# An adaLN block with linear attention and a butterfly FFN on one core: bias rows written by ScalarE and by DMA, last butterfly stage by DMA, last group in two halves, a new order

## The chip, the core and the metric

The kernel runs on one core of a Trainium2 chip. The metric is device microseconds of one launch; three runs of the kernel before took 138.93 to 139.29 us, their median is 139.12. The engines are TensorE (PE in the profile; its weight loads PEld), VectorE (DVE), ScalarE (ACT) and GpSimd (POOL); SyncE (SP) issues nearly all DMAs.

## What is computed

x is 4 batches of 1024 tokens with 128 features, float32. `mod` is six rows of 128 for each batch from silu(c) @ wmod.

```python
h = layernorm(x) * (1 + ca) + sa
q = elu(h @ Wq.T + bq) + 1;  k = elu(h @ Wk.T + bk) + 1;  v = h @ Wv.T + bv
kv = einsum('nshd,nshm->nhmd', k, v)                  # 16 heads of 8, per batch
z = 1 / einsum('nlhd,nhd->nlh', q, k.sum(axis=1) + 1e-6)
hs = einsum('nlhd,nhmd,nlh->nlhm', q, kv, z) @ Wd.T + bd + h
x = x + ga * (layernorm(hs) * gamma + beta)
h = layernorm(x) * (1 + cb) + sb
h = butterfly(h @ W_exp + b_exp, up_weights)          # 512 wide, 9 stages
h = butterfly(gelu(h + up_bias), down_weights)
x = x + gb * (h @ W_con + b_con + down_bias)
```

## The kernel before

The 4096 tokens are 8 groups (g = 0 to 7, two for each batch b) of 4 tiles of 128 tokens. The weights are folded first: the modulation goes into `wp[b]` (x-side weights of q, k, v), and both butterflies are built into two 128x512 matrices, `w_up` and `w_down`, the latter times gb for each batch (`w_down_g`, `gate_w_down(b)` on GpSimd). The program has no scheduler: each engine's queue is a list of calls at the end of its block, written by hand, and engines meet at semaphores. The two tables `TRANSPOSES` and `PRODUCTS` (L24, L29) say in which order the tiles through PSUM banks 0, 1 and bank 5 are made, so that `bank_for` and `bank5` know which reader to wait for.

For each group the queue of TensorE has `transposes1` (normalised x, L1176), two `qk_product` (q and k, L1187), `sums` (k transposed times the normalised x, L1199), then for a batch `kv_products` and `m_product` (L1236 to L1246), then `q_transposes` (L1279) and `attention` (L1287), `transposes3` (L1295), four `up(g, c)` (L1307, into banks 2 to 4) and four `down(g, c)` (L1325, summed in bank 6 or 7). ScalarE normalises (`norm1`, `norm2`, `norm3`), copies transposed tiles to SBUF (`save_n1T` and its like), makes elu's parts (`clamp`, `exps`) and the gelu of each up product. VectorE has the statistics, `phi`, the attention divisors, `attention_out`, `residual` and `final(g)`, which adds the down product in PSUM to x; SyncE stores the group after it. GpSimd takes the inverse roots (`scale1`, `scale2`, `scale3`), `divisor`, and the products with rows that are repeated on all partitions: `scale_r` (1+ca), `gated` (ga * gamma), `add_beta` (ga * beta).

What the change touches, as it stands before:
- **QKV biases**: three rows of one partition, `brow`, by DMA; `bias_one` adds 1; a matmul with a column of ones (`biases`, L1352) repeats them over the partitions in PSUM, ScalarE copies (`save_biases`) and `save_wp` adds them.
- **1+ca rows**: GpSimd repeats silu(c) (`silu_copies`), four pairs of matmuls (`ca_rows`, L1366) give the rows on all partitions, VectorE copies them (`save_ca`).
- **The other rows** (ga * gamma, ga * beta, gb, and the FFN bias times gb split into three bf16 parts): columns on GpSimd (`columns`), a transpose (`rows_transpose`), a copy, a DMA to DRAM and DMAs back, with each row repeated on 128 partitions for the first three (`rep`), and on 3 partitions for the bias (`fb_p`).
- **FFN bias**: the first product into the bank of a group is a bf16 matmul of ones with `fb_p` (L1321).
- **Butterfly stages 2 to 8**: each is loaded compactly to 2 to 128 partitions and spread over all 128 with a matmul by a 0/1 matrix (`spread`, L1252, `picked`), where VectorE multiplies the stages together (`product_low`, `product_top`).

## Time and profile before

| | us |
|---|---|
| median of three runs | 139.12 |
| the profiled execution, its own time | 140.0 |
| its span, first to last instruction | 138.0 |
| TensorE busy | 127.5 |
| ScalarE busy | 96.4 |
| GpSimd busy | 95.0 |
| VectorE busy | 94.6 |

The span is what the rows below divide; between it and the time of the same execution lie 2.0 us of launch and end. TensorE's busy time is a sum of modelled ends of matmuls that overlap in the pipeline, so the chain, whose pieces don't overlap, is the better price of one matmul. A float32 matmul stands in the trace as two instructions.

### The profile page before, as it was taken

Reading aid. Unit: us, or ns where it says so; the run is one execution under the profiler, and the core shown is the slowest. Engines: PE = TensorE matmul, PEld = TensorE weight load, DVE = VectorE, ACT = ScalarE, POOL = GpSimd, SP = SyncE. Lnnn points to the kernel's source line nnn. Section 1 sums busy time; section 2 is a strip of 40 time slices with the busy share of each in tenths; the row PEclk is TensorE's granted clock in tenths of the full one; section 3 lists DMA queues with packets and bytes.
Section 4 is the critical chain, followed back from the end, with each engine's and each line's share of the span. In section 5 each row is a group of like instructions: output and inputs, shape, how many; then the busy total and the mean of one; then the engine's idle time right before and its main releaser. Section 6 shows DMA issues by size and latency. Waiting matters only on the chain.

```text
span 138.0 us, 2492 instructions
## 1 busy us (share of the span) xinstructions
PE 127.5 (92%) x744; PEld 97.4 (71%) x744; DVE 94.6 (69%) x343; ACT 96.4 (70%) x194; POOL 95.0 (69%) x143
## 2 busy tenths in 40 slices
PE   0696899999999998998999999999999999999990
PEld 0472698788788697977488496695794848759390
DVE  4869794895999999868999989693967506200102
ACT  4123769888949958998798856978786896453610
POOL 7586588635878999398999999997995792700000
PEclk9999999999999999999999999999999999999999
DMA  4798013000610000000000200200013002020202
GB/s 129 217 300 237 15 12 86 5 0 3 196 36 0 5 0 2 0 0 0 5 0 0 76 0 0 83 0 0 2 43 113 0 0 76 0 81 0 76 0 76
DMA packets 7324, 6.46 MB, mean 47 GB/s; under 512 B 2654, under 2 KB 4876, under 8 KB 7312
## 3 DMA queue, kind: packets, MB, share of 16 engines
q1 hardware_dynamic: 7160, 6.18, 14.3%
...
## 4 chain that ended last, share of the span: by engine, by line
PE 79%; ACT 6%; DMA 4%; SPq 4%; issue 2%; DVE 1%; ACTq 0%
PE bank L1325 22%; PE bank L1307 20%; PE bank L1187 9%; DMA q<-in_L_attn_Wd_dram 4%; PE bank L1252 4%; PE bank L1287 4%; PE bank L1199 3%; SPq L339 2%; PE bank L1279 2%; PE bank L1295 2%; PE bank L1231 2%; PE bank L1176 2%; PE bank L1321 2%; ACT e L638 2%; PE bank L1366 1%
## 5 line engine op out<-in xcount | busy, mean ns | idle before, releaser
L1325 PE MATMUL bank<-w_down_g,act 128*128 128x128 f32 x256 | 32.0, 278 | 0.0
L1325 PEld LDWEIGHTS bank<-w_down_g,act 128*128 128x128 f32 x256 | 29.9, 192 | 2.3 <-issue 1.6
L1307 PE MATMUL bank<-h3T,w_up 128*128 128x512 f32 x64 | 29.3, 593 | 0.0
L694 ACT ACTIVATE act<-bank,b_up 128x512 f32<-128x512 f32 x32 | 21.3, 681 | 7.7 <-PE bank L1307 7.7
L968 DVE TENSOR_TENSOR x<-bank,x 128x512 f32<-128x512 f32 x8 | 5.5, 686 | 21.3 <-PE bank L1325 21.3
L1307 PEld LDWEIGHTS bank<-h3T,w_up 128*128 128x128 f32 x64 | 11.3, 191 | 10.0 <-issue 10.0
L675 ACT ACTIVATE n<-x,nb,rs 128x128 f32<-128x128 f32 x32 | 13.1, 484 | 2.4 <-POOL nb L466 2.4
L415 POOL TENSOR_TENSOR n<-n,rep 128x512 f32<-128x512 f32 x8 | 10.2, 1276 | 5.3 <-PE bank L1199 5.3
L663 ACT ACTIVATE nh<-hs,nb,rs 128x128 f32<-128x128 f32 x32 | 13.1, 487 | 0.5 <-POOL nb L458 0.5
L625 ACT ACTIVATE n<-x,nb,rs 128x128 f32<-128x128 f32 x28 | 11.6, 486 | 2.4 <-POOL nb L444 2.4
L463 POOL TENSOR_TENSOR rs<-ve,power 128x4 f32<-128x4 f32 x8 | 8.8, 1097 | 6.4 <-DVE ve L964 6.2
L1187 PE MATMUL bank<-wp,hT 128*128 128x256 f32 x48 | 12.8, 393 | 0.0
L897 DVE TENSOR_TENSOR qk<-e,bank 128x512 f32<-128x512 f32 x16 | 10.2, 680 | 2.6 <-ACT e L644 2.6
L638 ACT ACTIVATE e<-bank,one 128x512 f32<-128x512 f32 x16 | 10.7, 690 | 1.7 <-PE bank L1187 1.7
L433 POOL TENSOR_TENSOR nh<-nh,rep 128x512 f32<-128x512 f32 x8 | 10.2, 1274 | 2.5 <-ACT nh L663 2.5
L421 POOL TENSOR_TENSOR x<-x,rep 128x512 f32<-128x512 f32 x8 | 10.1, 1274 | 1.0 <-DMA rep<-rows_dram 1.0
L427 POOL TENSOR_TENSOR qz<-qk,ks_rep 128x512 f32<-128x512 f32 x8 | 10.1, 1278 | 0.4 <-DVE ks_rep L908 0.4
L684 ACT ACTIVATE h3T<-bank,sbc,cb 128x512 f32<-128x512 f32 x8 | 6.2, 777 | 5.7 <-PE bank L1295 5.7
L1187 PEld LDWEIGHTS bank<-wp,hT 128*128 128x128 f32 x48 | 8.7, 198 | 1.5 <-issue 0.4
L455 POOL TENSOR_TENSOR rs<-ve,power 128x4 f32<-128x4 f32 x8 | 8.8, 1096 | 1.3 <-DVE ve L947 1.1
L440 POOL TENSOR_TENSOR rs<-ve,power 128x8 f32<-128x8 f32 (+1 forms) x5 | 7.0, 1402 | 2.9 <-DVE ve L883 2.9
L1199 PEld LDWEIGHTS bank<-qk,n 128*128 128x128 f32 x64 | 8.2, 192 | 0.8 <-DVE qk L897 0.3
...
## 6 DMA issues: line engine op xcount, KB each, us to landing
x<-L_attn_input_tensor_dram SPq DMA_DIRECT2D x8, 256.0 KB, 5.2
out_dram<-x SPq DMA_DIRECT2D x8, 256.0 KB, 2.0
...
wmod_s<-in_L_wmod_dram SPq DMA_DIRECT2D x1, 256.0 KB, 3.5
q<-in_L_ffn_W_exp_dram SPq DMA_DIRECT2D x1, 256.0 KB, 2.9
wcon_s<-in_L_ffn_W_con_dram SPq DMA_DIRECT2D x1, 256.0 KB, 2.6
...
```

The source lines that it names most:

```text
L415: pool.tensor_tensor(tiles(n1, g), tiles(n1, g), per_tile(g // 2, 0), ALU.mult).then_inc(r_done, 1)
L433: pool.tensor_tensor(nh[:, g % 2, :, :], nh[:, g % 2, :, :], per_tile(g // 2, 1), ALU.mult).then_inc(gg_done, 1)
L625: ins = sc_e.activation(n1[:, s, :], x[:, s, :], ACT.Identity, bias=nb1[:, s:s + 1], scale=rs1[:, s:s + 1])
L638: sc_e.activation(e[:, i % 4, :], bank[2 + i % 3][:, :], ACT.Relu, bias=one[:, :], scale=-1.0).then_inc(below_done, 1)
L663: ins = sc_e.activation(nh[:, g % 2, t, :], hs[:, g % 2, t, :], ACT.Identity, bias=nb2[:, g % 2, t:t + 1], scale=rs2[:, g % 2, t:t + 1])
L675: ins = sc_e.activation(n3[:, g % 2, t, :], x[:, 4 * g + t, :], ACT.Identity, bias=nb3[:, g % 2, t:t + 1], scale=rs3[:, g % 2, t:t + 1])
L694: sc_e.activation(act[:, g % 2, c, :], bank[2 + u % 3][:, :], ACT.Gelu, bias=b_up[:, c:c + 1]).then_inc(gelu_done, 1)
L897: dve.tensor_tensor(qk[:, s:s + 2, :].rearrange("p t d -> p (t d)"), e[:, i % 4, :], bank[2 + i % 3][:, :], ALU.max).then_inc(phi_done, 1)
L1187: ins = pe.matmul(bank[2 + i % 3][:, t * 2 * D:(t + 1) * 2 * D], hT[g % 4][:, at:at + P], wp[:, b, 0:2 * D], start=True, stop=True)
L1199: ins = pe.matmul(bank[6][:, b * D:(b + 1) * D], n1[:, s, :], qk[:, s, D:2 * D], start=(k == 0 and t == 0), stop=(k == 1 and t == TILES - 1))
L1307: pe.matmul(bank[2 + u % 3][:, :], w_up[:, c, :], h3T[:, g % 2, :], start=True, stop=True).then_inc(up_mm, 1)
L1325: ins = pe.matmul(to[:, t * P:(t + 1) * P], act[:, g % 2, c, t * P:(t + 1) * P], w_down_g[:, g // 2, c, :], start=False, stop=(c == CH - 1 ...
```

## The change

- The FFN bias is a fifth row in the same DMA round trip (`rows_dram` has five rows now, 1+ca among them). `preset(g)` on ScalarE writes it, repeated for four tiles, into the PSUM bank of group g, and the down products of `down(g, 0)` add to it. The bf16 matmul is gone.
- The QKV biases are loaded by three DMAs straight to 128 partitions (`b_rep`); GpSimd adds 1 and scales. The matmul and the copy are gone.
- `ca_rows`, `save_ca` and `silu_copies` are gone; `scale_r(0)` waits for the rows from DRAM.
- Stage 8 of both butterflies comes by four DMAs of 64 partitions with 4 KB for each, the same 4 KB for all; `spread_top` is gone, `product_top` reads SBUF. The other stages are spread as before.
- The last group's down product goes to two banks, tiles 0 and 1 to bank 7, tiles 2 and 3 to bank 5, and `final_half`, `final_rest` and two stores of 128 KB finish it.
- x of groups 2 and 3 is loaded ahead of the second part of wmod, and all four queues are in a new order.

Cut to its core:

```diff
-TRANSPOSES = ("n0 w n1 n2 n3 r n4 n5 q0 q1 n6 d n7 b q2 q3 f0 q4 f1 q5 f2 q6 f3 q7 f4 f5 f6 f7").split()
+TRANSPOSES = ("n0 n1 w r n2 n3 n4 q0 q1 n5 n6 d b n7 q2 q3 f0 f1 q4 q5 f2 f3 q6 q7 f4 f5 f6 f7").split()
...
+            def top_weights(i, w):
+                n = 2 * HID
+                for h in range(2):
+                    sp.dma_start(raw[64 * h:64 * h + 64, i, n:2 * n],
+                                 bass.AP(tensor=w.tensor, offset=w.offset + (NS - 1) * n + h - 1,
+                                         ap=[[0, 64], [1, n]])).then_inc(top_in[i], 16)
...
             for i, v in enumerate((bq, bk, bv)):
-                sp.dma_start(brow[:, i, :], v.rearrange("(a d) -> a d", a=1)).then_inc(brow_in, 16)
-            load_x(1)
+                sp.dma_start(b_rep[:, i, :], bass.AP(tensor=v.tensor, offset=v.offset, ap=[[0, P], [1, D]])).then_inc(brep_in, 16)
+            for g in range(1, 4):
+                load_x(g)
...
             for b in range(B):
-                sp.dma_start(rep[:, b, 1:4, :], bass.AP(tensor=rows_dram, offset=b * D,
-                                                        ap=[[0, P], [B * D, 3], [1, D]])).then_inc(rep_in, 16)
+                sp.dma_start(rep[:, b, :, :], bass.AP(tensor=rows_dram, offset=b * D,
+                                                      ap=[[0, P], [B * D, 5], [1, D]])).then_inc(rep_in, 16)
...
             def scale_r(g):
                 pool.wait_ge(sum_mm, g + 1)
                 if g == 0:
-                    pool.wait_ge(rep0_ready, 1)
+                    pool.wait_ge(rep_in, 16 * B)
...
+                pool.tensor_scalar(b_rep[:, 0:2, :], b_rep[:, 0:2, :], 1.0, 1.0 / D, ALU.add, ALU.mult).then_inc(brep_ready, 1)
+                pool.tensor_scalar(b_rep[:, 2, :], b_rep[:, 2, :], 1.0 / D, None, ALU.mult).then_inc(brep_ready, 1)
...
+            def preset(g):
+                sc_e.wait_ge(rep_in, 16 * B)
+                if g == 0:
+                    sc_e.wait_ge(prod_step[1], NS - 3)
+                elif g != 2:
+                    sc_e.wait_ge(out_done, max(1, g - 1))
+                if g == GROUPS - 1:
+                    sc_e.wait_ge(hs_done, GROUPS)
+                    for h in range(2):
+                        ins = sc_e.copy(halves(h), rep[:, B - 1:B, 4, :].to_broadcast([P, 2, D]))
+                    ins.then_inc(preset_done, 1)
+                    return
+                sc_e.copy(bank[down_bank(g)][:, :].rearrange("p (t d) -> p t d", t=TILES),
+                          per_tile(g // 2, 4)).then_inc(preset_done, 1)
...
                 if c == 0:
                     pe.wait_ge(wdg_done, g // 2 + 1)
-                    pe.matmul(to[:, :], ones3[:, :], fb_p[:, g // 2:g // 2 + 1, :].to_broadcast([3, TILES, D]),
-                              start=True, stop=False, skip_group_check=True)
+                    pe.wait_ge(preset_done, g + 1)
                 pe.wait_ge(gelu_done, CH * g + c + 1)
                 for t in range(TILES):
+                    if g == GROUPS - 1:
+                        to = bank[(7, 5)[t // 2]]
                     ins = pe.matmul(to[:, t * P:(t + 1) * P], act[:, g % 2, c, t * P:(t + 1) * P],
                                     w_down_g[:, g // 2, c, :], start=False, stop=(c == CH - 1), skip_group_check=True)
+                    if g == GROUPS - 1 and c == CH - 1 and t == 1:
+                        ins.then_inc(half_mm, 1)
...
-            def spread_top(i):
-                spread(i, NS - 1, 0).then_inc(sel8_mm[i], 1)
```

The order at three places. First TensorE, from the transposes of the QKV weights (L1346) up to the butterfly spreads, before:

```order
L1346 MATMUL bank<-ident,q 128x128 x3
L1231 MATMUL bank<-wT,q 128x384
L1358 MATMUL bank<-sc,wmod_s 128x4 x4
L1352 MATMUL bank<-brow,ones_d 128x384
L1176 MATMUL bank<-ident,n 128x128 x4
L1381 MATMUL bank<-ident,q 128x128
L1231 MATMUL bank<-wT,q 128x384
L1374 MATMUL bank<-ident,q 128x128 x4
L1366 MATMUL bank<-wmod_s,rep 128x128 x4
L1187 MATMUL bank<-wp,hT 128x256 x2
L1176 MATMUL bank<-ident,n 128x128 x4
```

and now (L1352 is the same transpose, L1247 `input_weights`, L1193 `transposes1`, L1204 `qk_product`, L1359 `modulation2`, L1378 `rows_transpose`):

```order
L1352 MATMUL bank<-ident,q 128x128 x3
L1247 MATMUL bank<-wT,q 128x384
L1193 MATMUL bank<-ident,n 128x128 x8
L1204 MATMUL bank<-wp,hT 128x256 x4
L1359 MATMUL bank<-sc,wmod_s 128x4 x4
L1247 MATMUL bank<-wT,q 128x384
L1367 MATMUL bank<-ident,q 128x128 x4
L1204 MATMUL bank<-wp,hT 128x256 x4
L1378 MATMUL bank<-ident,colbuf 20x128
```

The products of q and k of group 0 come right behind the transposes of groups 0 and 1; the second half of the modulation and the transposes of W_exp are behind them, and the Wd transpose further down.

Second GpSimd, from the diagonal matrices `d_mat` to the first beta additions (L421), before:

```order
L492 TENSOR_SCALAR d_mat<-ident,dtmp 128x128 x4
L440 TENSOR_TENSOR rs<-ve,power 128x8
L442 TENSOR_TENSOR mr<-mv,rs 128x8
L444 TENSOR_SCALAR nb<-mr 128x8
L415 TENSOR_TENSOR n<-n,rep 128x512 x2
L427 TENSOR_TENSOR qz<-qk,ks_rep 128x512 x2
L415 TENSOR_TENSOR n<-n,rep 128x512
L421 TENSOR_TENSOR x<-x,rep 128x512 x3
```

and now, where L427 is `divisor` and L415 `scale_r`:

```order
L489 TENSOR_SCALAR d_mat<-ident,dtmp 128x128 x4
L440 TENSOR_TENSOR rs<-ve,power 128x8
L442 TENSOR_TENSOR mr<-mv,rs 128x8
L444 TENSOR_SCALAR nb<-mr 128x8
L440 TENSOR_TENSOR rs<-ve,power 128x8
L442 TENSOR_TENSOR mr<-mv,rs 128x8
L444 TENSOR_SCALAR nb<-mr 128x8
L427 TENSOR_TENSOR qz<-qk,ks_rep 128x512
L415 TENSOR_TENSOR n<-n,rep 128x512 x2
L427 TENSOR_TENSOR qz<-qk,ks_rep 128x512
L415 TENSOR_TENSOR n<-n,rep 128x512
L421 TENSOR_TENSOR x<-x,rep 128x512 x4
```

The two last `scale1` (L440 to L444, groups 4 and 5 and groups 6 and 7) stand behind the columns and diagonals, `divisor(0)` is ahead of the first `scale_r`, and there are four beta additions instead of three.

Third ScalarE near the end, from `norm3(6)` (L675 before) to the last gelus (L694), before:

```order
L675 ACTIVATE n<-x,nb,rs 128x128 x4
L694 ACTIVATE act<-bank,b_up 128x512 x2
L684 ACTIVATE h3T<-bank,sbc,cb 128x512
L675 ACTIVATE n<-x,nb,rs 128x128 x4
L694 ACTIVATE act<-bank,b_up 128x512 x3
L684 ACTIVATE h3T<-bank,sbc,cb 128x512
L694 ACTIVATE act<-bank,b_up 128x512 x5
```

and now, with `norm3` at L666, gelu at L685, `save_h3T` at L675 and `preset` at L701 and L698:

```order
L666 ACTIVATE n<-x,nb,rs 128x128 x4
L685 ACTIVATE act<-bank,b_up 128x512
L701 COPY bank<-rep 128x512
L685 ACTIVATE act<-bank,b_up 128x512 x2
L675 ACTIVATE h3T<-bank,sbc,cb 128x512
L685 ACTIVATE act<-bank,b_up 128x512 x2
L698 COPY bank<-rep 128x256 x2
L685 ACTIVATE act<-bank,b_up 128x512 x3
```

`preset(6)` stands behind the first gelu of group 6, and the two parts of `preset(7)` behind the first gelu of group 7.

## Rows read from the trace of the kernel before

**Rows 1.** The page, part 1: engine, busy us, share of the span, instructions.
```profile
PE 127.5 (92%) x744; PEld 97.4 (71%) x744; DVE 94.6 (69%) x343; ACT 96.4 (70%) x194; POOL 95.0 (69%) x143
```

**Rows 2.** The page, part 4: the chain that ended last, by engine.
```profile
PE 79%; ACT 6%; DMA 4%; SPq 4%; issue 2%; DVE 1%; ACTq 0%
```

**Rows 3.** Busy time by stretch: stretch, length, busy us (instructions) by engine, clock, DMA.
```profile
14.38:65.35 50.97, 49.85 (x308) 41.86 (x309) 42.54 (x144) 43.41 (x87) 38.46 (x55) 1.00 0.09 24
65.35:134.81 69.46, 69.44 (x413) 50.20 (x411) 40.57 (x141) 48.53 (x98) 46.95 (x61) 1.00 0.07 28
20.15:66.25 46.10, 44.98 (x288) 37.44 (x287) 38.54 (x111) 39.57 (x77) 34.72 (x45) 1.00 0.09 25
66.25:131.44 65.19, 65.19 (x382) 46.62 (x381) 39.69 (x139) 48.27 (x97) 46.32 (x61) 1.00 0.08 29
39.51:68.37 28.86, 27.90 (x179) 22.68 (x179) 25.63 (x80) 23.99 (x48) 25.13 (x28) 1.00 0.00 1
```

**Rows 4.** The chain in order of time: start us, length us, what.
```profile
16.85 1.71 PE bank L1366 x8
...
46.18 1.09 PE bank L1252 x2
...
69.23 0.32 PE bank L1321
...
83.48 0.22 PE bank L1245 x2
```

**Rows 5.** Timeline of TensorE and VectorE at the start: start, length, line, instructions.
```profile
7.98 1.71 PE L1358 MATMUL bank<-sc,wmod_s 128*128 128x4 f32 x8
9.62 1.64 PE L1352 MATMUL bank<-brow,ones_d 1*128 1x384 f32 x2
12.05 1.09 PE L1176 MATMUL bank<-ident,n 128*128 128x128 f32 x4 [0.79 <-DVE n L889]
...
18.35 1.33 PE L1187 MATMUL bank<-wp,hT 128*128 128x256 f32 x4
19.51 0.60 PE L1176 MATMUL bank<-ident,n 128*128 128x128 f32 x4
...
11.31 1.11 DVE L889 TENSOR_SCALAR n<-x,rs,nb 128x128 f32<-128x128 f32 x4
```

**Rows 6.** ScalarE's groups by line and shape: busy us, mean ns, idle before.
```profile
L625 ACT ACTIVATE n<-x,nb,rs 128x128 f32<-128x128 f32 x28 | 11.6, 486 | 2.4 <-POOL nb L444 2.4
...
L638 ACT ACTIVATE e<-bank,one 128x512 f32<-128x512 f32 x16 | 10.7, 690 | 1.7 <-PE bank L1187 1.7
...
L644 ACT ACTIVATE e<-e 128x1024 f32<-128x1024 f32 x8 | 8.5, 1061 | 0.2
...
L684 ACT ACTIVATE h3T<-bank,sbc,cb 128x512 f32<-128x512 f32 x8 | 6.2, 777 | 5.7 <-PE bank L1295 5.7
...
L657 ACT COPY qT<-bank 128x512 f32<-128x512 f32 x8 | 4.7, 582 | 3.0 <-PE bank L1279 2.8
```

**Rows 7.** Timeline of GpSimd.
```profile
28.70 1.27 POOL L415 TENSOR_TENSOR n<-n,rep 128x512 f32<-128x512 f32 x1 [2.22 <-PE bank L1199]
...
39.51 3.75 POOL L421 TENSOR_TENSOR x<-x,rep 128x512 f32<-128x512 f32 x3 [1.01 <-DMA rep<-rows_dram]
...
67.10 1.27 POOL L471 TENSOR_TENSOR w_down_g<-w_down,rep 128x512 f32<-128x512 f32 x1
```

**Rows 8.** ScalarE's copy of the rows (timeline), and the stretch of their broadcast.
```profile
32.06 0.24 ACT L722 COPY wmod_s<-bank 12x128 f32<-12x128 f32 x1
...
36.00:38.00 2.00, 2.00 (x12) 1.21 (x10) 1.90 (x5) 1.97 (x4) 1.33 (x2) 1.00 0.97 286
```

**Rows 9.** The last VectorE pass (timeline), and the stores (page, part 6).
```profile
134.83 0.69 DVE L968 TENSOR_TENSOR x<-bank,x 128x512 f32<-128x512 f32 x1 [6.83 <-PE bank L1325]
...
out_dram<-x SPq DMA_DIRECT2D x8, 256.0 KB, 2.0
```

More of the change, by code:

```diff
@@ L180, in adaln_block_kernel @@
         cols_in = sem("cols_in")
-        brow_in = sem("brow_in")
+        brep_in = sem("brep_in")
         raw_in = [sem(f"raw_in{i}") for i in range(2)]
+        top_in = [sem(f"top_in{i}") for i in range(2)]
         wexp_in = sem("wexp_in")
@@ L226, in adaln_block_kernel @@
         sel_mm = [sem(f"sel_mm{i}") for i in range(2)]
-        sel8_mm = [sem(f"sel8_mm{i}") for i in range(2)]
         prod_step = [sem(f"prod_step{i}") for i in range(2)]
@@ L346, in weights @@
                                      ap=[[8, P], [2 * HID, 2], [1, 8]])).then_inc(raw_in[i], 16)
-                for t in range(2, NS):
+                for t in range(2, NS - 1):
                     n = 4 * 2 ** t
@@ L604, in _ @@
             add_beta(6)
+            gate_w_down(2)
+            add_beta(7)
             scale2(6)
-            gate_w_down(2)
+            scale2(7)
             gated(6)
-            scale2(7)
+            gated(7)
             scale3(6)
-            gated(7)
-            add_beta(7)
             scale3(7)
@@ L819, in _ @@
             gelu(1, 0)
+            save_qT(4)
             gelu(1, 1)
+            save_m(2)
             gelu(1, 2)
+            gelu(1, 3)
             norm3(2)
-            gelu(1, 3)
+            preset(2)
             save_qT(5)
             save_h3T(2)
-            save_m(3)
+            norm3(3)
             gelu(2, 0)
+            save_h3T(3)
             gelu(2, 1)
             gelu(2, 2)
+            gelu(2, 3)
+            gelu(3, 0)
             norm2(4)
-            norm3(3)
-            gelu(2, 3)
+            norm2(5)
@@ L849, in _ @@
             gelu(4, 3)
+            norm2(6)
+            preset(5)
             norm2(7)
@@ L858, in _ @@
             gelu(6, 0)
+            preset(6)
             gelu(6, 1)
@@ L863, in _ @@
             gelu(7, 0)
+            preset(7)
             gelu(7, 1)
@@ L984, in pick @@
                 dve.wait_ge(id_ready, 1)
-                for t in range(3, NS):
+                for t in range(3, NS - 1):
                     k = 2 ** (9 - t)
@@ L1132, in _ @@
             divide(4)
[L1133 removed]
             save_kv(3)
+            divisors(5)
+            divide(5)
+            final(0)
             residual(2)
[L1136 to L1138 removed]
+            residual(3)
             attention_out(4)
+            divisors(6)
             stats2(4)
[L1141 to L1144 removed]
             final(1)
[L1146 removed]
             attention_out(5)
@@ L1525, in _ @@
             down(3, 1)
-            up(3, 2)
-            up(3, 3)
+            down(3, 2)
+            attention(6)
+            down(3, 3)
             transposes3(4)
-            down(3, 2)
             attention(7)
-            down(3, 3)
             transposes3(5)
```

481 lines of the change are left out of this document (215 added, 266 removed).

## The prediction

> **What bounds the kernel now.** I read the share of busy time first: TensorE is busy for 127.5 of 138.0 us, the other three for 94.6 to 96.4 [rows 1]. The chain of waits gives TensorE 79% of the span [rows 2]. The busy time by stretch then splits the kernel in two. From 65.35 us (`up(0, 0)`, the first product of the FFN) to 134.81 (the last down-product) TensorE is busy for 69.44 of 69.46 us while ScalarE has 20.9 us to spare: here each microsecond of TensorE work is one of time. From 14.38 to 65.35 TensorE is busy for 49.85 of 50.97 us, but ScalarE for 43.41. From 20.15 to 66.25 (the first gelu) ScalarE works 39.57 us, is idle for 6.53, and has two things to feed TensorE with: normalised, transposed tokens and the exponentials of q and k [rows 3]. The reader should see that the second stage has one limit, the first nearly two.
>
> **What leaves TensorE.** Eight bias products of 0.32 us each, 2.56 in all; two spreads of the last butterfly stage of 1.09 each, 2.18; the 1+ca rows, 1.71 [rows 4]. The product that repeats the QKV biases took 1.64 us at 9.62, before TensorE was the limit [rows 5]: it counts nothing in the sum. Of the three in the full stretch the total is 6.45 us.
>
> **What hides and what does not: the FFN stage.** All eight bias products lie after 65.35. Against them `m_product(2)` moves from before `up(0, 0)` to behind it, two products of 0.22 us each, like the one of `m_product(3)` in the rows [rows 4]: +0.44. Net gain of the stage 2.56 - 0.44 = 2.12 us. In place of each bias product ScalarE writes a 128x512 tile from SBUF to PSUM. The trace has no such write. The nearest rows are the copy of 128x512 from PSUM to SBUF, 0.58 us, and the pass over 128x1024 within SBUF, 1.06 or 0.53 for 512 columns [rows 6]; I take 0.58, with 0.53 to 0.78 as bounds (the upper is the activation with scale and bias). Seven of the eight fall into the stage: 4.1 us (3.7 to 5.5) of ScalarE's 16.9 idle us between 66.25 and 131.44 [rows 3]. The cover holds on average. It fails where a preset waits in ScalarE's queue for a late `final` and gelus stand behind it. I followed the one that looks worst: `preset(4)` waits for `final(2)`, which stands behind `residual(4)` on VectorE. From the end of `attention(5)` I count four VectorE passes of up to 0.69 [rows 9], a GpSimd product of 1.27 [rows 7] and, an estimate, 4.5 us for two sets of statistics and a scale: some 8.5 us. TensorE has 14 us of products to run (eight ups, seven downs, three sets of transposes) before it needs the gelu behind. `preset(7)` has the least room: TensorE reaches `down(7, 0)` 2.7 us after `up(6, 3)`, and gelu, gelu, preset take about 2.0. So nothing is charged there.
>
> **The first stage.** Here I walk the new order. TensorE no longer waits for Wd or makes 1+ca rows before `qk_product(0, 0)`; it waits for the normalised group 1 on VectorE, whose four passes ended at 12.42 before and should end at about 12.5 again (the order of the statistics around them hardly moves), and runs `transposes1(1)` and then qk_product(0, 0) at 13.6, against 18.35 before [rows 5]. At this time it runs at the lower of its two levels (1.2 and 2.4 GHz): the clock column reads 1.00 for every stretch [rows 3], but four transposes took 1.09 us at 12.05 and 0.60 at 19.51 [rows 5]. So the two products last 1.75 us each, up to 17.1, `modulation2` 1.71, up to 18.8, and `input_weights(1)` and `first_transposes` end near 20. ScalarE, behind them in `save_first`, is done with it at about 20.7. At that point it has finished clamps, exponentials and a transposed copy more than before at 20.15 (0.58, twice 0.69 and 1.06, less what they overlap: 2.9 us), but not the norms of groups 2 and 3 (eight of 0.49 less overlap: 3.3 us) [rows 6]. Small copies leave and join in equal amounts. Its remaining work up to the first gelu is thus 39.57 + 3.3 - 2.9 plus `preset(0)`, 0.58: 40.6 us. With no idle time it would reach gelu(0, 0) at 61.3; with all the 6.5 us of before at 67.8. I take half, 3.3 us, because TensorE has 2.2 us less to do there and runs ahead of ScalarE more often: 64.6 against 66.25, a gain of 1.6. So of 3.9 us taken from TensorE ahead of 65.35 only some 40% arrives.
>
> **The rows by DMA.** `scale_r(0)` on GpSimd now waits for the rows from DRAM; before, it ran at 28.70, and the first operation to wait for them was the beta addition at 39.51 [rows 7]. Gates are ready near 19.9 (they wait for modulation2), the five columns take GpSimd to 21.2, TensorE transposes them near 22, and ScalarE copies them at about 24.2, behind the norms and clamps of its queue. From that copy to the landed rows it was 32.06 to 39.51, 7.45 us [rows 7, 8]. Now 1 MB of last-stage weights stands in the DMA engines from about 21.5, which at the 286 GB/s of full engines [rows 8] is 3.7 us, so the small write lands perhaps 1.5 us later, and the rows are 1.31 MB instead of 0.79, 1.8 us more, partly under the issues: 34.5 us. SP's queue holds nothing else there. GpSimd then does what it did from 39.51 to 68.37, 25.1 us busy [rows 3], plus three scale_r, a divisor and a beta addition of 1.27 each [rows 7], 31.5 us (`scale3(1)` comes ahead for `scale2(2)`, of equal length), to the end of `gate_w_down(0)`, without which `down(0, 0)` can't start: 66.0. From there TensorE has 65.26 - 2.24 + 0.86 + 0.44 = 64.3 us of products left (69.55, where the first bias product ended [rows 4], to 134.81, less seven biases, plus `up(0, 3)` and m_product(2)): 130.3. ScalarE's count gives 134.81 - 1.6 - 2.1 = 131.1. The later one decides: 131.1, a gain of 3.7.
>
> **Smaller edits.** The end: last `final` over 256 columns instead of 512, half of 0.69 [rows 9], gains 0.34; its store of 128 KB for 256 KB, which landed in 2.0 us [rows 9], gains 0 to 0.6; together I take 0.6 (0.3 to 0.9). VectorE loses the 1+ca pass, 0.7 us, and one of six copies in `pick`, but the other five now stand behind the first statistics and delay the first weights by about 1.1 us; that is in the walk. Reading the last stage from SBUF instead of PSUM keeps 512 columns a pass and is costed at nothing (bounds -0.3 to +0.5 a pass, VectorE has idle time). b_rep on 128 partitions costs GpSimd about 1.3 us for 0.84, in front of the second scale, which is not ready until 8.8 anyway.
>
> **The sum.** 1.6 + 2.1 + 0.6 = 4.3 us off a span of 138.0. The profiled run took 140.0 and the median of the three is 139.12; I put the same 4.3 against the median: 134.8.
>
> **Rivals.** (B) *TensorE's work is all that counts*, with its stalls as they were. Before, from 14.38 on, it took 120.43 us, 2.2 of them because of the low clock up to 18.5 (half of 4.2). The new order is continuous from 12.5: 120.43 - 2.2, less the removed work at full rate, 2.56 + 2.18 + 0.89, plus 1.1 for modulation2 and the Wd transpose, which now lie inside, plus 3.0 for the low clock (half of 12.5 to 18.5): 116.7 us, an end at 129.2 for 134.81, with the tail 6.2 us: 132.9. For it speaks TensorE's 92%, against it ScalarE's 40.6 us. (C) *The removed time becomes waits*: ScalarE keeps all but 0.8 us of its idle time up to the first gelu, and each of seven presets delays a down-product by half its length, 0.29, 2.0 of the 2.1 us. With the tail of 0.6 the gain is 1.5: 137.6. This is also the case in which the change takes out what it says, but off the path. (D) *A late clock*: TensorE's start is thinner, with a gap of about 2 us before 12.5, and products stay at half rate 3 us longer; by 1.09 against 0.60 that costs about half of it, 1.5 us: 136.3. The Trainium skill, "TensorE: Matmul & The Clock Gate" (part 1, on what is happening), says the low rate is the default and that sustained activity releases it; by that rule the rise would come late, by the trace alone it comes at 18.5 as before, and the sum assumes the latter. (E) *Rows come late, slower*: the one mechanism is the chain gates, copy, DRAM, four 320 KB broadcasts, scale_r(0), and then 31.5 us of GpSimd. TensorE's end is the landing + 95.8, so it decides from a landing at 39.6 on (134.81 + 0.6 - 95.8), just where it was before; at 42 us the kernel is 2.4 us slower, 141.5. Against it speaks that the copy moves 8 us forward; for it the 1 MB ahead in the engines.
>
> **Chances.** Forecast 0.58 (own range 133.5 to 136.2), B 0.18, C 0.12, D 0.03, E 0.09. Least difference that a measurement of this kernel tells from none: 0.3%, 0.4 us. C's worst third, 0.04, is within it; E alone is beyond on the slow side, 0.09; the rest, 0.87, is faster. The range 132.2 to 138.0 leaves out E, the worst of C and the best of B, 0.18 together.
>
> **What would show it.** Right: no bias product between the downs, and 65.35 to the end shorter by about 2.1; first gelu between 63.5 and 65.5 with ScalarE over 90% busy from 20 to 64; presets of 0.53 to 0.6 us; rows landed before 36; qk_product(0, 0) near 13.6. Wrong: GpSimd or VectorE waiting for the rows past 39, a preset as the releaser of down-products, the first gelu at or after 66, or TensorE idle by more than 1 us after it.

## The result: slower, because the rows come late, and the profile after

The change takes 146.19 us (median of 4 runs, 145.91 to 146.51) against 139.03 for the kernel before on the same chip (4 runs, 138.77 to 139.29): ratio 1.052, 95% interval 1.049 to 1.055. Forecast was 134.8, a gain. The profiled execution took 146.11, its span is 144.4 (138.0 before). Some executions of a kernel are over 1.5% slower than its fastest, mostly at a lower mean clock of TensorE: all medians count them, the ratios leave them out.

The page's parts 1 and 4 of the kernel after, then its busy time by stretch:

```profile
PE 123.4 (85%) x722; PEld 96.6 (67%) x722; DVE 93.1 (64%) x342; ACT 99.7 (69%) x201; POOL 95.3 (66%) x134
...
PE 56%; DVE 15%; DMA 12%; issue 5%; POOL 4%; SPq 3%; ACT 3%; POOLq 0%; DVEq 0%
```
```profile
20.15:75.09 54.94, 47.65 (x289) 39.92 (x288) 43.17 (x139) 42.09 (x85) 39.36 (x49) 0.91 0.19 50
39.00:41.00 2.00, 2.00 (x15) 1.63 (x14) 0.00 (x0) 2.00 (x6) 2.00 (x2) 1.00 0.02 4
41.19:51.40 10.21, 6.86 (x29) 5.96 (x29) 7.44 (x21) 4.14 (x12) 8.96 (x9) 0.50 0.00 0
75.09:141.62 66.53, 66.52 (x410) 50.17 (x408) 39.15 (x137) 52.28 (x107) 46.09 (x58) 1.00 0.08 29
```

And of before, `up(0, 0)` in TensorE's timeline and the stage from there to the last down-product:

```profile
65.19 3.60 PE L1307 MATMUL bank<-h3T,w_up 128*128 128x512 f32 x8
...
65.19:134.80 69.61, 69.60 (x414) 50.35 (x412) 40.72 (x144) 48.53 (x98) 46.95 (x61) 1.00 0.07 28
```

To be read against [rows 1 to 3]. TensorE is busy only 4.1 us less, though some 8 us of products are gone [rows 4, 5]: from 41.19 on it worked 6.86 us at half the clock, and that work took about 3.4 us longer. Its share of the chain fell from 79% to 56%; VectorE and the DMA engines have 27% of it. The last row of after is the FFN stage from `up(0, 0)` to the last down-product: 66.5 us, TensorE never idle, against 69.6 before. The first stage lost ten. And a part of it ran at the lower clock, 0.50 of full speed (1.2 of 2.4 GHz) from 41.2 to 51.4 us, where before had no such stretch.

Timelines of TensorE, of SyncE's queue (DMA issues), GpSimd and VectorE of the kernel after:

```profile
12.87 1.09 PE L1193 MATMUL bank<-ident,n 128*128 128x128 f32 x4 [3.16 <-DVE n L897]
15.81 1.08 PE L1193 MATMUL bank<-ident,n 128*128 128x128 f32 x4 [1.85 <-DVE n L897]
16.69 3.62 PE L1204 MATMUL bank<-wp,hT 128*128 128x256 f32 x8
...
46.72 1.11 PE L1289 MATMUL bank<-ident,qn 128*128 128x128 f32 x4 [3.35 <-DVE qn L932]
...
75.09 1.02 PE L1317 MATMUL bank<-h3T,w_up 128*128 128x512 f32 x2
```
```profile
3.61 0.47 SPq L356 DMA_DIRECT2D b_rep<-in_L_attn_bv_dram  x1
4.12 1.38 SPq L330 DMA_DIRECT2D x<-L_attn_input_tensor_dram  x3
...
22.68 1.17 SPq L348 DMA_DIRECT2D raw<-_L_ffn_down_weights_dram  x2
23.89 1.23 SPq L348 DMA_DIRECT2D raw<-in_L_ffn_up_weights_dram  x2
...
26.30 0.33 SPq L375 DMA_DIRECT2D rows_dram<-wmod_s  x1
30.42 2.18 SPq L378 DMA_DIRECT2D rep<-rows_dram  x4
```
```profile
10.14 0.41 POOL L477 TENSOR_SCALAR b_rep<-b_rep 128x256 f32<-128x256 f32 x1 [3.46 <-DMA b_rep<-in_L_attn_bv_dram]
...
38.71 2.51 POOL L415 TENSOR_TENSOR n<-n,rep 128x512 f32<-128x512 f32 x2 [4.60 <-DMA rep<-rows_dram]
41.19 1.26 POOL L427 TENSOR_TENSOR qz<-qk,ks_rep 128x512 f32<-128x512 f32 x1
...
50.27 1.02 POOL L455 TENSOR_TENSOR rs<-ve,power 128x4 f32<-128x4 f32 x1 [1.25 <-DVE ve L955]
...
55.49 1.85 POOL L455 TENSOR_TENSOR rs<-ve,power 128x4 f32<-128x4 f32 x1 [2.47 <-DVE ve L955]
```
```profile
10.73 0.87 DVE L884 BATCH_NORM_STATS2 bn<-x 128x6 f32<-128x128 f32 x4 [4.67 <-DMA x<-L_attn_input_tensor_dram]
...
37.23 0.69 DVE L932 TENSOR_TENSOR qn<-qk,z 128x512 f32<-128x512 f32 x1
...
42.48 0.69 DVE L923 TENSOR_REDUCE den<-qz 128x64 f32<-128x512 f32 x1 [4.55 <-POOL qz L427]
...
44.86 1.81 DVE L932 TENSOR_TENSOR qn<-qk,z 128x512 f32<-128x512 f32 x1
```

Reading them in time order:

1. **Start.** The three `b_rep` loads (L356) and group 1 of x behind them are issued by 4.5 us, but GpSimd gets `b_rep` at 10.14 and VectorE x of group 1 at 10.73 (L884), after a wait of 4.67 us. The norms of groups 0 and 1 stand behind that, and TensorE waits 3.16 us, then 1.85, for them (L1193). `qk_product(0, 0)` (L1204) starts at 16.69, not at 13.6.
2. **Rows.** Written to DRAM from 26.30, broadcast from 30.42 (the write took 4.1 us), in SBUF at 38.6. GpSimd had waited 4.60 us for them.
3. **Behind the waiting instruction.** `scale_r(0)`, `(1)` take 2.51 us, then comes `divisor(1)` (L427) at 41.19, which doesn't need the rows. VectorE waited 4.55 us for it, TensorE 3.35 us for what VectorE makes of it (L1289, `q_transposes(1)`). Of these 3.35 us some 1.1 come from the last pass before: L932 took 1.81 us, beside GpSimd's beta additions, where the same pass for group 0 took 0.69 at 37.23.
4. `up(0, 0)` (L1317) starts at 75.09 against 65.19 before, 9.9 us later. The stage behind gives 3.1 back, the end 0.4: 9.9 - 3.1 - 0.4 = 6.4, the difference of the spans.

### The profile page after: what moved, and what is told of

It reads as the page before. It is cut to its first block, busy times and chain, and to the rows that moved or that the text cites. A ratio compares the mean times of both kernels' runs of the same rounds, so it can differ in the third digit from the quotient of the medians.

```text
span 144.4 us, 2446 instructions
## 1 busy us (share of the span) xinstructions
PE 123.4 (85%) x722; PEld 96.6 (67%) x722; DVE 93.1 (64%) x342; ACT 99.7 (69%) x201; POOL 95.3 (66%) x134
## 4 chain that ended last, share of the span: by engine, by line
PE 56%; DVE 15%; DMA 12%; issue 5%; POOL 4%; SPq 3%; ACT 3%; POOLq 0%; DVEq 0%
PE bank L1329 19%; PE bank L1317 19%; DMA rep<-rows_dram 5%; DMA x<-L_attn_input_tensor_dram 5%; PE bank L1297 4%; DVE qk L905 3%; DMA rows_dram<-wmod_s 3%; PE bank L1204 2%; PE bank L1305 2%; PE bank L1215 2%; PE bank L1289 2%; PE bank L1193 2%; DVE bn L884 2%; DVE qn L932 1%; POOL rs L455 1%
## 5 line engine op out<-in xcount | busy, mean ns | idle before, releaser
L1329 PEld LDWEIGHTS bank<-w_down_g,act 128*128 128x128 f32 x256 | 30.5, 192 | 3.8 <-issue 3.6
L1329 PE MATMUL bank<-w_down_g,act 128*128 128x128 f32 x256 | 31.2, 275 | 0.0
L1317 PE MATMUL bank<-h3T,w_up 128*128 128x512 f32 x64 | 30.0, 597 | 0.0
L685 ACT ACTIVATE act<-bank,b_up 128x512 f32<-128x512 f32 x32 | 21.3, 685 | 6.6 <-PE bank L1317 6.3
L1317 PEld LDWEIGHTS bank<-h3T,w_up 128*128 128x128 f32 x64 | 11.0, 190 | 9.0 <-issue 8.5
L1204 PE MATMUL bank<-wp,hT 128*128 128x256 f32 x48 | 15.0, 452 | 0.0
L666 ACT ACTIVATE n<-x,nb,rs 128x128 f32<-128x128 f32 x32 | 13.1, 490 | 1.9 <-POOL nb L466 1.9
L415 POOL TENSOR_TENSOR n<-n,rep 128x512 f32<-128x512 f32 x8 | 10.1, 1272 | 4.6 <-DMA rep<-rows_dram 4.6
L990 DVE TENSOR_TENSOR x<-bank,x 128x512 f32<-128x512 f32 x7 | 4.8, 687 | 12.4 <-PE bank L1329 12.4
L427 POOL TENSOR_TENSOR qz<-qk,ks_rep 128x512 f32<-128x512 f32 x8 | 10.1, 1274 | 2.6 <-DVE ks_rep L916 2.5
L455 POOL TENSOR_TENSOR rs<-ve,power 128x4 f32<-128x4 f32 x8 | 9.1, 1140 | 3.9 <-DVE ve L955 3.9
L1204 PEld LDWEIGHTS bank<-wp,hT 128*128 128x128 f32 x48 | 10.1, 227 | 2.3 <-issue 0.4
L1193 PE MATMUL bank<-ident,n 128*128 128x128 f32 x32 | 6.5, 350 | 5.3 <-DVE n L897 5.0
L421 POOL TENSOR_TENSOR x<-x,rep 128x512 f32<-128x512 f32 x8 | 10.4, 1324 | 0.0
L905 DVE TENSOR_TENSOR qk<-e,bank 128x512 f32<-128x512 f32 x16 | 10.2, 680 | 0.1
L961 DVE TENSOR_TENSOR x<-nh,x 128x512 f32<-128x512 f32 x8 | 5.5, 688 | 7.3 <-POOL nh L433 7.2
L463 POOL TENSOR_TENSOR rs<-ve,power 128x4 f32<-128x4 f32 x8 | 9.1, 1131 | 1.7 <-DVE ve L972 1.5
L1193 PEld LDWEIGHTS bank<-ident,n 128*128 128x128 f32 x32 | 5.0, 182 | 7.3 <-issue 4.3
```

What stands on the lines that cost most here:

```text
L455: pool.tensor_tensor(rs2[:, k, :], ve2[:, k, :], power[:, 0:TILES], ALU.pow).then_inc(rs2_done, 1)
L666: ins = sc_e.activation(n3[:, g % 2, t, :], x[:, 4 * g + t, :], ACT.Identity, bias=nb3[:, g % 2, t:t + 1], scale=rs3[:, g % 2, t:t + 1])
L685: sc_e.activation(act[:, g % 2, c, :], bank[2 + u % 3][:, :], ACT.Gelu, bias=b_up[:, c:c + 1]).then_inc(gelu_done, 1)
L905: dve.tensor_tensor(qk[:, s:s + 2, :].rearrange("p t d -> p (t d)"), e[:, i % 4, :], bank[2 + i % 3][:, :], ALU.max).then_inc(phi_done, 1)
L1193: ins = pe.transpose(to[:, t * P:(t + 1) * P], n1[:, 4 * g + t, :], ident[:, :])
L1204: ins = pe.matmul(bank[2 + i % 3][:, t * 2 * D:(t + 1) * 2 * D], hT[g % 4][:, at:at + P], wp[:, b, 0:2 * D], start=True, stop=True)
```

## The experiments

Ratios are to the kernel before, run on the same chip in the same call, with 95% intervals. After comes to 1.052.

**b_wait: the wait alone, in the order before.**

```diff
             def scale_r(g):
...
                 if g == 0:
                     pool.wait_ge(rep0_ready, 1)
+                    pool.wait_ge(rep_in, 16 * B)
```

> The kernel before with one thing more: scale_r(0) on GpSimd waits for the four broadcasts, as in the change. No work is added. In before the rows land at 39.5 us, scale_r(0) ran at 28.7, and divisor(0) and divisor(1) stand behind it. Theory (the wait that the change adds is a cost by itself, whatever the order and the start): q_transposes(0) and (1) wait, scale_r(0) starts at 39.5, GpSimd's chain to gate_w_down(0) ends near 74 to 76 instead of 68.4, and the whole is 6 to 8 us slower, ratio 1.04 to 1.06. Rival (only the new order is short of slack for it, the order before can absorb it): under 3 us, ratio below 1.02.

Measured 148.93 us, ratio 1.069 [1.063, 1.075]. GpSimd and TensorE of b_wait, and the stretch in which the clock fell:

```profile
38.77 2.48 POOL L416 TENSOR_TENSOR n<-n,rep 128x512 f32<-128x512 f32 x2 [12.98 <-DMA rep<-rows_dram]
41.21 2.48 POOL L428 TENSOR_TENSOR qz<-qk,ks_rep 128x512 f32<-128x512 f32 x2
...
45.52 1.12 PE L1280 MATMUL bank<-ident,qn 128*128 128x128 f32 x4 [7.73 <-DVE qn L925]
...
40.00:50.00 10.00, 4.48 (x19) 4.12 (x20) 7.00 (x9) 0.58 (x1) 9.50 (x8) 0.52 0.00 0
```

No work was added and TensorE kept all of its own. GpSimd sat idle for 13 us in front of one wait, for rows that it got at 38.8. Both divisors stand behind it and came 7.2 us later than before (41.21 for 34.04), TensorE stood for 7.7 us, and `up(0, 0)` came at 74.42, 9.2 us late, which is the size of the change's own loss. So such a wait is enough for a loss of this size. It is not a measure of the change's own, whose wait is 4.6 us and has one divisor behind it. More was lost than forecast (1.04 to 1.06): the clock was at its lower level when TensorE started again, and what ran from 45.5 on took double (1.12 us for four transposes).

**a_brep_late: b_rep behind x in SyncE's queue.** 
```diff
-            for i, v in enumerate((bq, bk, bv)):
-                sp.dma_start(b_rep[:, i, :], bass.AP(tensor=v.tensor, offset=v.offset, ap=[[0, P], [1, D]])).then_inc(brep_in, 16)
             for g in range(1, 4):
                 load_x(g)
+            for i, v in enumerate((bq, bk, bv)):
+                sp.dma_start(b_rep[:, i, :], bass.AP(tensor=v.tensor, offset=v.offset, ap=[[0, P], [1, D]])).then_inc(brep_in, 16)
```

> The changed kernel with the three repeated-bias DMAs issued behind x of groups 1 to 3. Theory (late rows and the divisor behind them decide, the biases only the start): x of group 1 is there near 6.3 us instead of 10.7, q and k of group 0 start 3 to 4 us earlier, but the rows still land at 38 to 39 us because their write stands behind the weights in SP's queue, so the whole gains 0 to 1.5 us: 144.7 to 146.2. Rival (the late start is the loss): 142 to 143.

146.65 us, 1.049 [1.043, 1.055]: missed. GpSimd of a_brep_late:

```profile
12.35 0.41 POOL L477 TENSOR_SCALAR b_rep<-b_rep 128x256 f32<-128x256 f32 x1 [5.63 <-DMA b_rep<-in_L_attn_bv_dram]
...
13.24 1.04 POOL L440 TENSOR_TENSOR rs<-ve,power 128x4 f32<-128x4 f32 x1
```

The loads landed still later, and `bias_one` stands ahead of `scale1(1)` in GpSimd's queue, so the wait only moved from x to b_rep. So moving these loads in SyncE's queue alone gains nothing that the runs show; `bias_one` behind `scale1(1)` on GpSimd was not tried. What the next run takes away is the loads themselves, which fill 128 partitions by reading one row of 512 B 128 times.

**a_brow: that part undone.** The QKV biases again as three rows, one product, one ScalarE copy (`brow` lies in partition 0 of b_rep).

```diff
-                sp.dma_start(b_rep[:, i, :], bass.AP(tensor=v.tensor, offset=v.offset, ap=[[0, P], [1, D]])).then_inc(brep_in, 16)
+                sp.dma_start(brow[:, i, :], v.rearrange("(a d) -> a d", a=1)).then_inc(brow_in, 16)
...
+                pe.matmul(bank[6][:, 0:3 * P], ones_d[0:1, :], brow[:, :, :], start=True, stop=True).then_inc(brep_mm, 1)
```

> The kernel after with the QKV biases as in the kernel before: three rows of 512 B to one partition, one product that repeats them, one ScalarE copy. b_rep is no longer read 128 times from DRAM. Theory: the first qk_product starts at 13.6 to 14.5 us instead of 16.7, because group 1 of x lands near 6 us again; the rows are copied 2 us earlier, but their landing gains less (36.5 to 38), as the 1 MB of weights stands ahead of them, so the total gains 1 to 3 us: ratio to before 1.03 to 1.045. Rival (the start doesn't matter, the landing of the rows and divisor(1) behind scale_r set everything): same as the change, 1.048 to 1.055.

145.22 us, 1.045 [1.039, 1.051]. `qk_product(0, 0)` started at 14.31, the rows were copied at 23.54 (26.02 in after), and GpSimd got them at 36.83 (38.71): 2.4 us less at the start became 1.0 us of the median and 2.0 of the profiled span. The interval overlaps that of after (1.049 to 1.055), so this part is small, and its size is not settled.

**a_div_first: divisor(1) ahead of scale_r(0) on GpSimd.**

```diff
             divisor(0)
+            divisor(1)
             scale_r(0)
             scale_r(1)
-            divisor(1)
```

> The changed kernel with divisor(1) ahead of scale_r(0) and scale_r(1) on GpSimd, nothing else. Theory: divisor(1) runs near 34 us, the 3.4 us stall of TensorE before the transposes of group 1 goes, and TensorE's clock doesn't fall or comes back sooner; attention_out(0) still waits for scale_r(0). 141.5 to 143.5. Rival (the rows' landing alone decides, since everything behind it on GpSimd stays as late): 145.5 to 146.2.

144.07 us (140.79 to 145.54), before 139.61 in the same call; the times spread too far for a ratio, and the median lies between theory and rival. In the profiled execution, the longest of the four, rows landed at 41.0, 2.3 us later than in after, and its span was still 0.7 us shorter: the stall before `q_transposes(1)` is gone. Two others, of 3.0 and 2.9 us, stand further on (45.2 and 53.5), and the clock fell later, at 49.4.

**a_top_late: the 1 MB of last-stage weights issued behind the four broadcasts.**

```diff
-            top_weights(1, down_w)
-            top_weights(0, up_w)
...
             for b in range(B):
                 sp.dma_start(rep[:, b, :, :], bass.AP(tensor=rows_dram, offset=b * D,
                                                       ap=[[0, P], [B * D, 5], [1, D]])).then_inc(rep_in, 16)
+            top_weights(1, down_w)
+            top_weights(0, up_w)
```

> The changed kernel with the four 256 KB DMAs of the last butterfly stage issued behind the broadcasts of the rows. Theory: the small write of the rows lands in 1.5 to 2 us instead of 4.1 and is issued 2.4 us earlier only if ScalarE's copy is there (26.0 us, so at 26.3 as now), the rows land near 35.5 to 36 instead of 38.6, and the kernel gains 2.5 to 4 us: 142 to 143.7. Rival (the transfers aren't in each other's way): 145.5 to 146.5.

144.75 us, 1.032 [1.025, 1.040]. The write of the rows took 1.3 us (25.65 to 26.96) for 4.1, but the last broadcast took 9.2 us, for 6.6 in after, with the weights now beside it; landing 37.7, 0.9 us earlier. Time and landing both missed the theory (142 to 143.7 us, 35.5 to 36). What stood ahead had delayed the write, what stands behind delays the broadcasts.

**a_three: the three edits together.**

> All three edits together. Theory: x in time, rows copied near 22 us and landed near 32, no stall ahead of the transposes of group 1, full clock from 18 us on: 135.5 to 138, faster than the kernel before. Rival (the new order itself is the loss): 140 or more.

140.94 us, 1.009 [1.006, 1.012]: most of the loss is gone, the forecast of 135.5 to 138 missed. `bias_one` waits until 12.3 as in a_brep_late, and the rows land at 39.0, no earlier than in after (38.6).

**a_four: a_brow, divisor(1) first, weights issued only when the rows have landed.**

```diff
+            sp.wait_ge(rep_in, 16 * B)
+            top_weights(1, down_w)
+            top_weights(0, up_w)
```

> The kernel after with three things undone: QKV biases by a product, divisor(1) ahead of scale_r(0), last-stage weights issued only when the rows have landed. It measures the four broadcasts alone in the DMA engines. Theory: rows copied near 24, landed by 33; no stall of TensorE over 1 us between 20 and 60, no fall of the clock; 135 to 137 us, ratio 0.97 to 0.985, faster than before. Rival 1 (four broadcasts that read the same rows 128 times are slow by themselves): landing at 36 or later, and 138 to 140 us. Rival 2 (the order itself starves TensorE in the middle, whatever the rows do): stalls stay and ratio over 1.0.

137.85 us (136.13 to 139.54), 0.980 [0.974, 0.986], faster than before. The ratio is that of the two runs in which the clock stayed at 1.00; in the other two its mean was 0.986 and 0.975, and with them the median is 1.3% below before. Lines and busy time of a_four:

```profile
32.64 2.98 POOL L419 TENSOR_TENSOR n<-n,rep 128x512 f32<-128x512 f32 x2 [0.83 <-DMA rep<-rows_dram]
...
65.17 1.02 PE L1326 MATMUL bank<-h3T,w_up 128*128 128x512 f32 x2
...
28.00:31.00 3.00, 2.54 (x14) 1.62 (x13) 2.83 (x13) 2.22 (x3) 1.71 (x2) 1.00 1.05 287
14.19:65.17 50.98, 46.66 (x297) 39.06 (x297) 44.88 (x151) 43.18 (x87) 40.24 (x49) 1.00 0.22 55
32.64:66.91 34.27, 30.70 (x209) 26.00 (x208) 31.33 (x88) 30.00 (x61) 32.33 (x33) 1.00 0.13 32
65.17:131.60 66.43, 66.42 (x410) 50.14 (x408) 39.13 (x137) 52.27 (x107) 46.06 (x58) 1.00 0.08 29
```

The rows were copied at 22.46 and written in 1.3 us. With nothing beside them the four broadcasts, issued from 24.0, were in SBUF at 32.6: 8.6 us for 1.31 MB, some 150 GB/s in the mean. In the middle they ran at 287 GB/s with all engines busy, the rate that the broadcasts of before had in [rows 8]; the rest of the 8.6 us is their start and end. GpSimd waited 0.83 us. In this execution the clock stayed at 1.00. Yet `up(0, 0)` came at 65.17, as in before, though TensorE had 3 us less to do ahead of it. So rival 2 is right in a weaker form: the whole gain is that of the FFN stage and the end.

**a_top_first: a_four with the weights where the change has them.**

> As a_four (QKV biases by a product, divisor(1) ahead of scale_r(0)), but with the 1 MB of last-stage weights where the change issues it, ahead of the rows. Against a_four it prices that placement. Theory: rows copied at 22.5 as there, landed at 36 to 37 instead of 32.6, and each microsecond of lateness arrives at the end: 3.5 to 4.5 us slower than a_four, ratio to before 1.00 to 1.015. Rival (divisor(1) first already takes the lateness off the path): within 1 us of a_four, ratio 0.975 to 0.99.

142.9 us (140.46 to 143.22), before 138.98; no ratio, for the same reason as in a_div_first. Rows copied at 22.86, landed at 38.4 against 32.6 in a_four: the placement of 1 MB is worth 6 us of landing. At the end it is 4 us between the shortest runs (140.46 for 136.13) and 5 between the medians, and that includes the clock, which fell in every run of a_top_first (means 0.952 to 0.975).

**a_warm: the clock's share.** 
```diff
             def q_transposes(g):
-                pe.wait_ge(qn_done, g + 1)
                 to = bank_for(f"q{g}")
+                if g == 1:
+                    for i in range(12):
+                        pe.transpose(to[:, 0:P], ident[:, :], ident[:, :])
+                pe.wait_ge(qn_done, g + 1)
```

> The kernel after with twelve transposes of ident (result not used) in TensorE's queue where it stalls, ahead of the wait for qn of group 1; they are extra work. Theory: the low clock from 41.2 to 51.4 us is a cost of its own; with TensorE kept busy it is back before 47, and what ran at half rate from 46.7 to 51.4 takes half: 1 to 2.2 us faster than the change, ratio to before 1.035 to 1.045. Rival (the clock only fills time that TensorE would wait for others anyway): within 0.5 us of the change, 1.048 to 1.055. Third: the clock stays low as long as before, and then the run tells nothing on its price.

144.72 us, 1.036 [1.030, 1.042], 1.5 us faster than the change by the medians and 2 by the ratios, with more work. TensorE of a_warm:

```profile
45.32 1.62 PE L1289 MATMUL bank<-ident 128*128 128x128 f32 x12
47.38 0.66 PE L1292 MATMUL bank<-ident,qn 128*128 128x128 f32 x4 [0.44 <-DVE qn L932]
...
42.20:45.60 3.40, 3.40 (x14) 2.92 (x14) 2.45 (x5) 1.75 (x5) 3.40 (x4) 0.50 0.00 0
```

And a stretch of a_brep_late, which has no such transposes:

```profile
42.17:45.58 3.41, 3.40 (x12) 2.50 (x11) 2.38 (x5) 1.79 (x5) 3.41 (x4) 0.50 0.00 0
```

In this trace the granted clock was 0.50 only from 42.2 to 45.6, and the transposes at 47.38 took 0.66 us where after took 1.11. A shorter stretch of low clock went with 1.4 us less of span. That the twelve transposes shortened it is not shown: the first began at 45.32, 0.3 us before the clock was back, and in the profiled execution of a_brep_late the clock was low over the same stretch, with a span of 143.1 us for 143.0. Nor is the price of the clock settled, at most some 2 of the 9.9 us: the four runs of after had mean clocks of 0.962 to 0.985, and the one with 0.985 was the longest. The clock fell before the stall: in after TensorE was busy for all of 39 to 41 us, with the small products of `spread_low(1)` among others, and the stall began at 43.4. What lets it fall there is open.

**b_preset: the presets alone, in the order before.** The FFN bias goes as a fourth row; GpSimd's columns, the transpose and the copy change with it. The kernel leaves part of the FFN bias out of the result, since the start flags of the sums stay as in before; the instructions are all there.

```diff
                 if c == 0:
                     pe.wait_ge(wdg_done, g // 2 + 1)
...
-                    pe.matmul(to[:, :], ones3[:, :], fb_p[:, g // 2:g // 2 + 1, :].to_broadcast([3, TILES, D]),
-                              start=True, stop=False, skip_group_check=True)
+                    pe.wait_ge(preset_done, g + 1)
...
             gelu(4, 1)
+            preset(4)
...
             gelu(6, 0)
+            preset(6)
```

> The kernel before with one part of the change alone: the FFN bias goes as a fourth row through DRAM, and ScalarE copies it into the bank; the order and all else stay. My step: eight bias products leave a stretch in which TensorE has no idle time. Theory A (the term is right): 8 x 0.32 = 2.56 us less, from which late presets may take some; 136.6 to 137.4 us by the batch's own time of before at 139.1, ratio 0.982 to 0.988. Theory B (the term is larger: the profile after shows the stage shorter by 2.9 us although m_product(2) came in): ratio 0.975 to 0.981. Rival C (presets become waits): same as before, ratio 0.995 to 1.005.

137.58 us, 0.988 [0.985, 0.992], at the edge of theory A. TensorE's bias products of before, then the stage from `up(0, 0)` of b_preset and where it stalls:

```profile
L1321 PE MATMUL bank<-fb_p,ones 3*128 3x512 bf16 x8 | 3.1, 385 | 0.0
```
```profile
65.66:133.70 68.04, 66.42 (x406) 49.62 (x404) 39.73 (x145) 51.86 (x105) 46.33 (x61) 1.00 0.08 28
...
107.00 2.92 PE L1307 MATMUL bank<-w_down_g,act 128*128 128x128 f32 x24 [0.84 <-issue]
...
121.52 1.13 PE L1307 MATMUL bank<-w_down_g,act 128*128 128x128 f32 x8 [0.70 <-ACT bank L677]
```

TensorE's busy time in the stage is 66.4 us, for 69.6 before: the eight bias products cost 3.2 us, 0.40 each, not the 0.32 of the chain's rows [rows 4]. But 1.6 us came back as idle time: presets of groups 4 and 6 stood behind gelus. Rival C's mechanism, in two places.

**b_best: before with presets moved to where ScalarE is idle, and the last group in halves.**

```diff
             save_h3T(4)
+            preset(4)
+            preset(5)
...
             save_h3T(6)
+            preset(6)
...
-            final(7)
+            final_half()
+            final_rest()
```

> The kernel before, order, rows and start as they were, with only the two parts that the runs show as gains: presets by ScalarE (those of groups 4 to 6 placed where ScalarE is idle, so that TensorE doesn't wait as it did for 0.8 and 0.7 us in b_preset) and the last group in two halves. Theory: 3.2 us of bias products and 0.4 us at the end, less nothing: span 134.2 to 134.8 against 138.0, ratio 0.972 to 0.98. Rival (the stretch without bias products becomes bound by VectorE and GpSimd, so the idle time only moves): span 135.5 to 136.5, ratio 0.982 to 0.99.

136.25 us, 0.978 [0.972, 0.983]; span 133.6. (The start flags that b_preset left as in before are set as in the change here.) These two parts alone give as much as the best version of the whole change, a_four with 0.980.

**b_best_top: b_best with the last stage by DMA as well.** 
```diff
             weights(1, down_w)
+            top_weights(1, down_w)
+            top_weights(0, up_w)
...
-            spread_top(1)
...
-                dve.wait_ge(sel8_mm[i], 1)
+                dve.wait_ge(top_in[i], 32)
```

> As b_best, the order before with presets and halves, plus the third part of the change: the last butterfly stage comes by DMA to all partitions and the two spreads of 1.09 us leave TensorE ahead of up(0, 0). The 1 MB is issued before the rows are ready, some 6 us ahead of their copy at 31. My prediction said that some 40% of what leaves TensorE ahead of up(0, 0) arrives. Theory (that share holds where nothing waits for late rows): 0.6 to 1.3 us less than b_best, ratio to before 0.968 to 0.974. Rival 1 (all of it arrives): 2.2 us less, ratio 0.96 to 0.964. Rival 2 (nothing arrives, VectorE and GpSimd bound this stage): ratio 0.975 to 0.982, up(0, 0) at most 0.3 us earlier after its own start of qk_product(0, 0).

138.48 us (136.67 to 140.3), 0.988 [0.982, 0.993]: slower than b_best by about 1%, though the ends of the two intervals touch, and outside all three expectations. `product_top` on VectorE and what GpSimd did meanwhile, b_best first, then b_best_top:

```profile
39.89 1.07 DVE L323 TENSOR_TENSOR r_dn<-n,bank 128x512 f32<-128x512 f32 x1
...
45.91 1.07 DVE L323 TENSOR_TENSOR r_up<-n,bank 128x512 f32<-128x512 f32 x1 [0.28 <-PE bank L1272]
...
38.49 3.75 POOL L414 TENSOR_TENSOR x<-x,rep 128x512 f32<-128x512 f32 x3 [1.39 <-DMA rep<-rows_dram]
...
45.20 2.51 POOL L420 TENSOR_TENSOR qz<-qk,ks_rep 128x512 f32<-128x512 f32 x2
```
```profile
40.21 1.37 DVE L326 TENSOR_TENSOR r_dn<-n,raw 128x512 f32<-128x512 f32 x1
...
47.13 2.03 DVE L326 TENSOR_TENSOR r_up<-n,raw 128x512 f32<-128x512 f32 x1
...
39.32 4.63 POOL L426 TENSOR_TENSOR x<-x,rep 128x512 f32<-128x512 f32 x3 [1.68 <-DMA rep<-rows_dram]
...
46.91 3.40 POOL L432 TENSOR_TENSOR qz<-qk,ks_rep 128x512 f32<-128x512 f32 x2
```

With the weights in PSUM the two passes took 1.07 us each. With both operands in SBUF they took 1.37 and 2.03 while GpSimd's beta additions beside the first grew from 3.75 to 4.63 and the divisors beside the second from 2.51 to 3.40: 1.2 and 1.9 us for the two engines together. That the passes slow each other is shown. That this alone ate the 2.2 us saved on TensorE is argued: the profiled execution of b_best_top took 138.76 us, and in it the clock was low from 55.8 to 59.3, behind both passes, which it was not in that of b_best.

**a_beta_late: a_four with add_beta(2), (3) behind gate_w_down(0).**

```diff
             add_beta(1)
-            add_beta(2)
-            add_beta(3)
...
             gate_w_down(0)
             divisor(5)
+            add_beta(2)
             scale2(2)
+            add_beta(3)
```

> As a_four, with add_beta(2) and add_beta(3) (1.36 us each) moved behind gate_w_down(0) on GpSimd. Nothing before 66 us needs them. In a_four GpSimd worked 33 of the 34.3 us from scale_r(0) at 32.6 to the end of gate_w_down(0), and up(0, 0) began at 65.2, as late as in before although TensorE has some 4 us less to do ahead of it. Theory (GpSimd is what bounds the first stage now): up(0, 0) and the end come 1.5 to 2.7 us earlier, ratio 0.96 to 0.97. Rival (VectorE, 4.9 of 5 us busy in most stretches there, bounds it, or the two take turns): under 1 us, ratio 0.973 to 0.982.

139.7 us (137.72 to 141.35), 0.993 [0.988, 0.997], slower than a_four rather than faster. GpSimd of a_beta_late:

```profile
43.46 1.02 POOL L459 TENSOR_TENSOR rs<-ve,power 128x4 f32<-128x4 f32 x1 [2.34 <-DVE ve L963]
...
48.64 1.88 POOL L459 TENSOR_TENSOR rs<-ve,power 128x4 f32<-128x4 f32 x1 [2.44 <-DVE ve L963]
...
38.83:42.24 3.41, 3.41 (x14) 2.94 (x13) 2.30 (x9) 1.37 (x4) 2.29 (x2) 0.50 0.22 50
```

The freed time turned into two waits for VectorE's statistics (L963), which the trace of a_four doesn't have. But the profiled execution here took 141.35 us, with a low clock from 38.8 to 42.2, that of a_four 136.13 with none, so what is the edit's and what the clock's in these waits is not separated. The theory failed. The result is outside the rival's range as well (0.973 to 0.982), and its idea, that VectorE and GpSimd bound the first stage in turns, fits the two waits without being shown.

## Why the prediction was wrong

- **The rows by DMA: the step that failed.** It put the landing at 34.5; it was 38.6. Of the 4.1 us, 1.8 came from the start (copy at 26.02 for 24.2), 1.3 from the write behind the 1 MB (4.1 for 1.3 us, 1.5 had been allowed), 1.0 from the broadcasts (8.2 us for 5.4 before; 1.35 more had been allowed) and the shorter step from copy to write.
- **Behind the landing.** It gave GpSimd 31.5 us of work to the end of `gate_w_down(0)`, a sum of busy time. Even with nothing in the way it took 34.3 (a_four, 32.3 of it busy), in after 38.2 and in b_wait 38.8. The sum left out that `divisor(1)` stands behind the waiting `scale_r(0)`, that VectorE and TensorE wait for it, and that GpSimd then waits for VectorE's statistics (1.25 and 2.47 us in after). It also took each pass at the length that it has alone, where VectorE and GpSimd slow each other.
- **Rival E had the mechanism and the place, but the wrong threshold.** It decided from 39.6 on, with TensorE's end at landing + 95.8. In after it is landing + 103.0, in a_four landing + 99. A landing at 39.5 was harmless before only because nothing but beta additions waited for it; b_wait, with the rows at 38.8, lost 9.9 us of time.
- **The first stage** was walked from `qk_product(0, 0)` at 13.6; it began at 16.7, as x of group 1 stood behind three slow loads that the sum had costed at GpSimd's passes alone. Even with the start mended and the rows early (a_four), none of the 1.6 us arrived.
- **Smaller edits.** Reading the last stage from SBUF was costed at nothing, with +0.5 us a pass as the bound. In the order of after the passes took 1.08 and 1.12 us, as before, but the inverse root that GpSimd ran beside the second took 1.85 us (55.49) for the 1.02 of the one at 50.27; in b_best_top a pass took up to 2.03.
- **The clock** was assumed at full speed once reached. It fell in the middle, in after and in b_wait, and in the profiled execution of every variant of after but a_four.
- **Right:** presets took 0.58 us and in after none was waited for; the FFN stage shortened by 3.1 us (2.1 predicted: the term was too small, as a bias product costs 0.40 us and not 0.32); the end gave 0.4 (0.6).

Still open: how the 9.9 us divide between the late landing, the divisor, the slower passes and the clock, since each edit moved the clock along with the rest; what lets the clock fall while TensorE is busy; and whether any order would let the 3.0 us taken from TensorE ahead of `up(0, 0)` arrive; a_four, a_beta_late and b_best_top, three tries, gained none of it.
